# Filler matmuls on a tile of zeros in TensorE's queue of an eight-stage vision tower

### Which function is being tuned?

```python
h = tokens(x) @ W                                  # patches, rfft, linear: (8, 1024, 64)
h = h + windowed_attention(layernorm(h))           # attn0: 4 heads, shifted windows of 64
h = h + moe(layernorm(h), experts=8, top_k=2)      # moe0: hidden 64
h = h + linear_attention(layernorm(h))             # attn1: 8 heads, with its own MLP
h = h + moe(layernorm(h), experts=8, top_k=2)      # moe1: hidden 256, relu
h = h + softmax_attention(layernorm(h))            # attn2: one head, 1024 x 1024 scores
h = h + moe(layernorm(h), experts=8, top_k=2)      # moe2: hidden 256, gelu
h = h + rwkv(layernorm(h))                         # attn3: a scan over 1024 tokens, then channel mix
h = h + moe(layernorm(h), experts=8, top_k=1)      # moe3: shared first layer, experts' second layers
```

### What was edited?

A tile of 128 x 256 float32 zeros is added and set by GpSimd in the first stage. A new helper `fill` issues `n` float32 matmuls of 128 x 128 by 128 x 256 on it into a PSUM bank that nothing reads at that time. Calls of it are put into TensorE's queue: at the start of every stage, and at several places inside the stages.

```diff
+        self.zeros = self.sb("zeros", [128, 256])

+def fill(nc, mem, bank, n):
+
+    for _ in range(n):
+        nc.tensor.matmul(bank[:, 0:256], mem.zeros[:, 0:128], mem.zeros[:], start=True, stop=True)

 # stage_tok
+            nc.gpsimd.memset(mem.zeros[:], 0.0).then_inc(S["zeroed"], 1)
             pe.wait_ge(S["folded"], 2)
+            pe.wait_ge(S["zeroed"], 1)
+            fill(nc, mem, mem.bank[5], 5)

 # stage_moe0, and the same in stage_moe_wide, stage_moe3, stage_attn2
             pe.wait_ge(mem.loaded[stage], 16)
+            fill(nc, mem, mem.bank[0], 10)
             turn_pairs(nc, pe, mem.xn, mem, S, T)

 # stage_moe_wide
             for n in range(1, AHEAD):
                 hidden(n)
+            fill(nc, mem, mem.bank[4], 10)
             turn_gates(nc, pe, S, gate, mem, T)
...
                 gather(PAIRS - 1, r).then_inc(S["out_psum"], 1)
+            fill(nc, mem, mem.bank[2], 6)

 # stage_moe3
             for j in range(4):
                 experts(j)
+            fill(nc, mem, CT, 16)
             pe.wait_ge(S["weights_ready"], 1)

 # stage_attn1
+            fill(nc, mem, UP[1], 6)
             turn_pairs(nc, pe, xn, mem, S, T)
...
             last.then_inc(S["num_psum"], 1)
+            fill(nc, mem, UP[1], 5)
             pe.wait_ge(S["num_ready"], 2)
...
             last.then_inc(S["merged"], 1)
+            fill(nc, mem, UP[1], 2)

 # stage_attn0
             pe.wait_ge(mem.loaded[stage], 16)
+            fill(nc, mem, SB[0], 6)
...
+            fill(nc, mem, SB[0], 8)
             pe.wait_ge(S["xs_ready"], 1)

 # stage_attn3
             for r in range(2):
+                if r == 0:
+                    fill(nc, mem, UP[3], 10)
                 pe.wait_ge(S["xn_ready"], r + 1)
...
                 nc.tensor.matmul(bank, w(name), ht[:], start=True, stop=True).then_inc(S["kvr"], 1)
+            fill(nc, mem, UP[3], 110)
             pe.wait_ge(S["sy_ready"], 2)
...
             last.then_inc(S["x1_psum"], 1)
+            fill(nc, mem, UP[3], 30)
             pe.wait_ge(S["xn_ready"], 4)
```

More of the change, by code:

```diff
@@ L190, in stage_tok @@
         tokens = sb("tokens", [128, 512])
-        S = open_sems(nc, ctx, "tok", ("x_first", "x_second", "edge", "fold_psum", "folded",
+        S = open_sems(nc, ctx, "tok", ("x_first", "x_second", "edge", "zeroed", "fold_psum", "folded",
                                        "tokens_psum", "tokens_ready", "turned"))
@@ L930, in _ @@
             pe.wait_ge(mem.loaded[stage], 16)
+            fill(nc, mem, PT[0], 10)
             turn_pairs(nc, pe, mem.xn, mem, S, T)
```

### What does the profiler show before the change?

One profiled execution on the slowest core, in us unless ns is written; L12 is line 12 of the kernel. 1 busy time (PEld: TensorE's weight loads), 2 busy tenths in 40 slices (PEclk: granted clock), 3 DMA queues, 4 the chain that ended last, 5 costly groups with the idle time before them and its releaser, 6 DMA issues. The chain is left out here.

```text
span 405.0 us, 4178 instructions; the slowest of 8 cores (403.4 to 405.0 us)
## 1 busy us (share of the span) xinstructions
PE 284.0 (70%) x1430; PEld 167.8 (41%) x1430; DVE 189.4 (47%) x611; ACT 119.9 (30%) x207; POOL 59.9 (15%) x63
## 2 busy tenths in 40 slices
PE   1939969784966661999958899499994501556990
PEld 1615968673424440432232478343243101343630
DVE  0165289704464437401452355430326797441565
ACT  1013146521404010476301445167530310205000
POOL 9122014613004014000010000200003000201000
PEclk9965669855695655699995799779997655566696
DMA  8991000000000000000000000000000000000001
GB/s 176 327 331 55 2 0 1 2 0 0 2 1 0 2 0 1 0 2 0 0 1 2 0 2 0 1 2 0 0 2 0 1 0 0 0 2 0 0 1 26
DMA packets 4868, 9.50 MB, mean 23 GB/s; under 512 B 1008, under 2 KB 3824, under 8 KB 4592
## 3 DMA queue, kind: packets, MB, share of 16 engines
q1 hardware_dynamic: 3488, 8.13, 6.5%
q10 hardware_dynamic: 1360, 1.11, 1.3%
HBM read 8.98 MB, written 0.26 MB: 23 GB/s over the span
## 5 line engine op out<-in xcount | busy, mean ns | idle before, releaser
L153 POOL TENSOR_TENSOR rs<-ve,halves 128x4 f32<-128x4 f32 x22 | 24.1, 1097 | 232.2 <-DVE ve L140 232.2
L437 PE MATMUL banks<-moe_xt,img_moe 64*128 64x512 f32 x152 | 49.9, 766 | 2.4 <-DVE moe_xt L330 1.5
L637 ACT ACTIVATE moe_hid<-banks,img_moe 128x1024 f32<-128x1024 f32 x32 | 35.0, 1113 | 25.9 <-PE banks L437 25.2
L315 PE MATMUL banks<-ident,xn 128*128 128x128 f32 x24 | 8.1, 440 | 35.7 <-DVE xn L145 35.7
L680 PE MATMUL banks<-moe_hid,img_moe 128*64 128x512 f32 x128 | 31.0, 605 | 0.0
L437 PEld LDWEIGHTS banks<-moe_xt,img_moe 64*128 64x128 f32 x152 | 15.0, 228 | 27.6 <-ACT moe_hid L637 15.7
L606 DVE SCALAR_TENSOR_TENSOR moe_wy<-banks,img_moe,moe_cwb 128x1024 f32<-128x1024 f32 x6 | 7.7, 1284 | 33.1 <-PE banks L680 33.1
L315 PEld LDWEIGHTS banks<-ident,xn 128*128 128x128 f32 x24 | 3.5, 203 | 39.0 <-issue 34.7
L1360 DVE SCALAR_TENSOR_TENSOR attn_p<-attn_e,attn_ws,attn_p 128x384 f32<-128x384 f32 x24 | 16.9, 703 | 0.7
L821 PE MATMUL banks<-img_moe,moe_hid 128*128 128x512 f32 x32 | 16.3, 662 | 0.0
L680 PEld LDWEIGHTS banks<-moe_hid,img_moe 128*64 128x64 f32 x128 | 7.8, 136 | 19.9 <-issue 18.2
(11 more groups left out here) (272 smaller groups left out, 537.3 us busy)
## 6 DMA issues: line engine op xcount, KB each, us to landing
img_moe<-image_moe SPq DMA_DIRECT2D x2, 1582.0 KB, 20.2
img_moe<-image_moe SPq DMA_DIRECT2D x1, 937.0 KB, 24.6
img_moe<-image_moe SPq DMA_DIRECT2D x1, 710.0 KB, 12.8
raw<-x ACTq DMA_DIRECT2D x2, 256.0 KB, 8.6
raw<-x SPq DMA_DIRECT2D x2, 256.0 KB, 9.1
img_attn<-image_attn SPq DMA_DIRECT2D x1, 451.0 KB, 22.9
img_attn<-image_attn SPq DMA_DIRECT2D x1, 433.5 KB, 11.3
img_attn<-image_attn SPq DMA_DIRECT2D x1, 385.0 KB, 13.4
```

The costliest lines, as they stand in the source:

```text
L153: nc.gpsimd.tensor_tensor(part(mem.rs, g), part(mem.ve, g), part(mem.halves, g), ALU.pow).then_inc(sems["rstd_ready"], 1)
L315: last = nc.tensor.transpose(banks[k // 2][:, 128 * (k % 2):128 * (k % 2) + 128], tokens[:, 2 * k:2 * k + 2, :].rearrange("p a c -> p (a c ...
L437: last = nc.tensor.matmul(banks[:, 512 * r:512 * r + 512], w1[rows_of(r), 128 * chunk:128 * chunk + 128], xt[rows_of(r), 0:512], start=Tru ...
L637: nc.scalar.activation(hid[:, n % RING], HB[n % 2][:], ACT.Relu if relu else ACT.Gelu, bias=b1[:, chunk:chunk + 1]).then_inc(S["hid_ready" ...
```

### What were the times without the change?

| what | value |
|---|---|
| time, median of 3 | 407.73 us (407.25 to 412.2) |
| the profiled execution: its time, its span | 406.8 us, 405.0 us |
| TensorE busy | 284.0 us (70%), 1430 records |
| TensorE weight loads busy | 167.8 us (41%) |
| VectorE busy | 189.4 us (47%) |
| ScalarE busy | 119.9 us (30%) |
| GpSimd busy | 59.9 us (15%) |
| mean granted TensorE clock, core 4 | 0.752 |
| granted clock, 175 to 200 us (middle of `moe1`) | 1.00 |
| granted clock, 341.5 to 347.6 us (in `attn3`) | 0.50 |
| TensorE's wait for the layernorm at line 315, all stages | 35.7 us in 12 waits |

### What did the forecast say?

Where fillers act, a chain of short dependent steps between VectorE, ScalarE and TensorE was taken to set the end. The terms 36.5 + 11 + 5 + 5 - 25 were given as 32 us, near 439; predicted 438 us, range 422 to 458.

### What happened to the run time?

Change in run time: +12.1%.

The changed kernel takes 460.29 us (median of 4 runs, 456.03 to 463.46), the kernel before 407.87 us beside it. The ratio is 1.121, with a 95% interval of 1.105 to 1.137. The ratios leave out executions in which part of the chip was disturbed, so that a kernel of which there were no others has a median here and no ratio. The ratio is equal to about 457 us, so what follows explains about 49 us.

What follows compares the result with a forecast made beforehand.

Steps and rivals of the forecast that it cites:

- Price of a filler: In TensorE's queue, one filler call takes about 0.44 us at full clock and twice that at half clock.
- Last attention: Layer 3 attention: 110 fillers outlast an 18.7 us wait, adding 29 to 30 us; thirty more add 7 us.
- The way to the other side: Fillers cost 0.17 us a call, all waits hide them, kernel about 388 us; chance of over 2% faster 0.07.
- Large MoE stages: Ten fillers ahead of line 447 add 3.5 us after slack, six behind the last gathering about 2; both stages 11 us.
- Last MoE: The 16 fillers in the last MoE stage cost some 5 us, as its bias waits behind them.
- Beginnings of stages: Ten fillers starting the stage after a large MoE add 1 us, or 3 at half clock; other beginnings cost 5.
- What the clock gives back: Faster matmuls over the eight stages save about 25 us, by halving TensorE pieces that chains wait for at half clock.

### Why was the prediction right on the direction and short on the size?

The main cause of the measured outcome is overshoot in TensorE's in-order queue: the fillers take longer than the waits that they were put into, above all the 110 and the 30 in the last attention. With those two calls alone added to the kernel before it took 442.1 us against 407.5, and with those two alone taken out of the changed kernel it took 425.8 us.

- **Price of a filler: right.** The forecast was 0.44 us per float32 call of 256 columns at full clock, twice that at half clock. The 110 took 47.6 us (0.433 each). Fillers that started at half clock took more: ten of them 7.4 us at the start of the first large MoE stage, against 4.4 us where the clock was 1.00.
- **Last attention: right.** Forecast 29 to 30 us and 7 us; measured 28.8 and 6.0, and 34.6 us for the two alone in a run of their own.
- **The way to the other side: did not occur.** It had the fillers at 0.17 us a call, so cheap that the waits would hide them all.
- **Large MoE stages: under-sized.** Ten fillers ahead of the gates were booked at 3.5 us after slack. There was no slack, since TensorE went straight from hidden chunks to the gates: 4.4 us each. The six at the end cost 2.2 us each at the barrier, where 2 was forecast. Together 13.2 us, where 11 was booked for both stages.
- **Last MoE: under-sized.** The 16 fillers were booked at 5 us and cost 7.0, because everything behind them, the bias and the last four experts' matmuls, moved by all of it. The fillers inside the two large MoE stages and the last one, put alone into the kernel before, brought the kernel from 407.7 to 427.9 us.
- **Beginnings of stages: under-sized.** The forecast had 1 us behind each large MoE stage, or 3 at half clock, and 5 for the others; only the 5 is in its sum, as the 11 for the large stages is already twice 3.5 and 2. The first transposes started later after the stage's beginning by 2.4, 3.9, 0.9, 2.6, 0.3 and 3.7 us (moe0, moe1, attn2, moe2, attn3, moe3), 13.8 us in all. The ten fillers took 4.4 us where the clock stood at 1.00 when they began (attn2, attn3), and 5.9 to 7.4 us in the four MoE stages, where they began at 0.50.
- **Missed term: the eight fillers ahead of the values in the first attention.** They stand on TensorE's path with no wait for them and take 5.4 us; the sum had nothing for them. In the profiled execution the faster clock behind them gave it all back (71.72 us for the stage, 71.86 before).
- **What the clock gives back: right within what can be told.** The costs above sum to 34.8 + 13.2 + 7.0 + 13.8 + 5.4 = 74 us, and the profiled span grew by 49, so about 25 us came back, as booked. This is what is left over and not a measurement of its own, and the forecast gave no row for its 25, so that the agreement may be luck. By the stage table it is 5.5 us in attn0, 5.3 in attn2, 3.6 in each large MoE stage, 3.1 in attn1, 1.6 in attn3, 1.0 in moe3 and 0.3 in moe0; the 1.1 us of the tokens stage are not the clock's. What failed is the sum of costs, 57.5 us in the forecast.
- **A third level of the clock: missed.** The forecast knew only full and half speed. With the fillers inside the tokens stage, attn0 and attn1 alone on the kernel before, it took 412.0 us against 407.7, and the loss goes with the clock: the four cores that were granted 0.81 there spanned 407.6 to 410.0 us, the four that were not 401.3 to 405.6, and all eight before 403.4 to 405.0.

So the likeliest value of 438 us was too low by about 20 us: the small filler groups were booked net of a slack that did not exist or at full clock where they began at half, and one group was left out. Some 2 us of it are arithmetic: the terms 36.5 + 11 + 5 + 5 - 25 give 32.5 us and 440, not 32 and 439, and 438 is lower again. The upper end, 458 us, lies between the 457 us of the ratio and the median of 460.3.

Two rivals are set aside as causes of these 49 us. Contention did not slow the other engines, whose busy times are those of before, and the 110 and 30 cost as much alone (34.6 us) as they did among all the others (33 us less without them). And fillers do not cost by presence: with 40 and 13 in place of 110 and 30 TensorE still waited 1.32 us for the scan, and the stage took 52.8 us, against 54.0 in the kernel before. Also, the fillers at the stages' starts alone made the kernel faster, 399.6 against 407.5 us (ratio 0.986, 0.980 to 0.992). The lower clock of 0.81 is a real cost of fillers in other kernels of this series, but no core of the changed kernel's profiled execution stood at it. Whether it has a part in those of 460 us and more, where single cores had a mean clock of 0.85, no trace shows.

### What carries over to other kernels?

A filler is free only while its engine would have waited. Price one call from a row of the same type and width at the clock of that place, divide the wait by it, and take fewer: behind a wait the clock can be at half (13 calls took 7.4 us, not 5.6). Put none where the timeline shows no wait ahead of the next matmul, nor behind the last matmul ahead of a barrier, which waits for it. In this kernel fillers at a stage's start paid where dense TensorE work follows, and hardly where short bursts do. Look at every core, not only the slowest: one may be granted another clock.

### What did the runs show that was not expected?

**A clock that is raised early can be missing later.** In the small MoE stage (moe0) the fillers brought the early matmuls to full speed, and on core 1 the late ones fell to half. These are the windows of the kernel before on core 4, from the stage's transposes to its end (the last number but two is the granted clock):

```profile
98.40:108.94 10.54, 9.71 (x37) 4.70 (x37) 4.68 (x39) 5.11 (x6) 1.65 (x2) 0.53 0.01 2
108.94:113.86 4.92, 4.15 (x22) 2.22 (x20) 2.96 (x4) 1.58 (x3) 0.00 (x0) 1.00 0.01 2
113.86:117.60 3.74, 3.66 (x18) 1.06 (x16) 2.34 (x3) 0.04 (x1) 0.00 (x0) 1.00 0.00 0
```

And these are the same pieces of work in the changed kernel, with the fillers themselves in the first row:

```profile
93.68:99.60 5.92, 5.92 (x20) 4.92 (x21) 3.64 (x22) 0.00 (x0) 3.50 (x3) 0.74 0.02 4
99.60:106.50 6.90, 5.67 (x37) 2.54 (x35) 4.21 (x38) 5.00 (x6) 0.00 (x0) 1.00 0.00 0
106.50:112.32 5.82, 5.05 (x22) 2.32 (x21) 3.85 (x4) 1.58 (x2) 0.00 (x0) 0.84 0.00 1
112.32:118.40 6.08, 6.08 (x18) 1.62 (x16) 1.44 (x2) 0.00 (x0) 0.00 (x0) 0.59 0.00 0
```

The gain of 3.6 us in the first piece (10.54 to 6.90) is lost again in the next two (4.92 to 5.82, 3.74 to 6.08). As the fillers also make the stage's first transposes 2.4 us late, the stage is 2.1 us longer. TensorE was idle for 1.2 us of the first piece and 0.8 us of the second; after that the clock fell to its half level, 1.2 GHz, and stood there for most of the third piece, in which TensorE worked without a break. The same happened behind the long fillers of the last attention, where 32 records took 6.6 to 6.8 us instead of 5.0.

That the fillers cause this is not shown. The late fall stands in the kernel before too, on cores 0, 1 and 6, where the third piece's 16 records took 5.35 us, and 3.65 on core 4. The first of these lines is of core 1, the second of core 4:

```profile
112.48 5.35 PE L553 MATMUL banks<-moe_hid,img_moe 128*64 128x512 f32 x16
113.86 3.65 PE L553 MATMUL banks<-moe_hid,img_moe 128*64 128x512 f32 x16
```

And with the 110 and 30 taken out of the changed kernel the 32 records took 7.1 us. So what the fillers change here may be only when the fall comes; what sets that moment is left open.

The Trainium skill, "TensorE: Matmul & The Clock Gate", Part 1, says that the throttled clock is the default and that activity releases it; this trace agrees in that the fillers at the start of moe0 begin at 0.50 (93.7 to 95.0 us) and end at 1.00 (97.0 to 99.6 us).

**A third level of the clock.** With only the fillers inside the tokens stage, attn0 and attn1, one core shows a granted clock of 0.81 while TensorE is busy without a break, and another shows 1.00 on the same work. The windows of the two cores (core 1 first) over the matmuls behind the eight fillers:

```profile
44.00:50.00 6.00, 6.00 (x52) 5.99 (x51) 1.29 (x2) 1.23 (x4) 0.00 (x0) 0.81 0.00 0
```

```profile
42.00:49.00 7.00, 7.00 (x75) 6.96 (x74) 1.29 (x2) 2.27 (x6) 0.00 (x0) 1.00 0.01 2
```

The eight fillers took 6.3 us on the first and 5.4 on the second, and the two cores' spans were 410.0 and 401.3 us. Cores 0 to 3, one die, all stood at 0.81 in parts of the first four stages, and cores 4 to 7 never did. Such stretches show in the kernel without the 110 and 30 as well, on cores 0 to 5 and not on 6 and 7 (whose spans are 416.2 and 411.7 us, against 424.0 on core 1), and in the one with 40 and 13. The profiles of the kernel before, and of the kernels with only the starts, only the long fillers or only those inside the MoE stages, show none. So the fillers inside the tokens stage, attn0 and attn1 were there each time, though in the profiled execution of the changed kernel they did not bring it about.

The Trainium skill, "TensorE: Matmul & The Clock Gate", "Seeing it yourself", describes a limit of peak current at 13/16 of the clock, for a die with three or more cores in dense matmuls, which operands of all zeros do not trip. The 0.81 agrees with 13/16. The page has it take a whole die, which agrees with cores 0 to 3 above, and not with the kernel without the 110 and 30, where cores 4 and 5 stood at 0.81 while 6 and 7 of the same die had 1.00. Of zeros, the changed kernel's long fillers ran at 1.00 on all eight cores between 330 and 360 us; fillers on other data were not tried, so no run here shows that zeros matter.

**Cores drift apart.** In the profiled executions the spans of the eight cores lay within 1.6 us before (403.4 to 405.0) and within 9.8 us after (444.4 to 454.2), though no core exchanges anything with another. As the time is that of the slowest core, a change that makes the granted clock vary from core to core pays its worst case.
